# Three-stage decoder layer on one core: fold weights loaded during the last local step, folds back to back, and a last stage whose second halves are added by three engines

## Chip, cores and metric

One core of a Trainium2 chip runs the whole program. The metric is the time of one execution on the device, in microseconds (us); the profile is one execution recorded by the hardware profiler. The engines are TensorE (PE; its weight loads are the rows named PEld), VectorE (DVE), ScalarE (ACT), GpSimd (POOL) and SyncE (SP), each with its own instruction stream; rows with "q" behind the engine (SPq) are transfers that it issues.

## What is computed

A decoder layer over x (64 sequences of 64 tokens, 256 wide): three stages, each added to its input and normalised over the last axis.

```python
x = _layernorm(x + _L0_attn_ref(x, Wq, Wk, Wv, Wo))                 # 16 heads, window of 64 and 16 global tokens
x = _layernorm(x + _L0_xattn_ref(x, ctx, Wq, w_kc_q, w_kc_kv, W_qr, W_kr, Wo))
x = _layernorm(x + _L0_ffn_ref(x, ids, gate_w, gate_b, W1, W3, W2, Ws1, Ws3, Ws2))
...
q_hk = (hidden_q @ Wq.T).reshape(b, s, H, K)
q_big = jnp.einsum('bshk,hkq->bshq', q_hk, w_kc_q)
q_r = jnp.einsum('bshq,hqr->bhsr', q_big, W_qr)
k_r = jnp.einsum('bld,hdr->bhlr', kv_rope, W_kr)
scores = jnp.einsum('bhsr,bhlr->bhsl', q_r, k_r)
attn = jax.nn.softmax(scores, axis=-1)
ctx_c = jnp.einsum('bhsl,bld->bhsd', attn, kv_rope)
ctx_lat = jnp.einsum('bhsd,hkd->bshk', ctx_c, w_kc_kv)
out = ctx_lat.reshape(b, s, H * K) @ Wo.T
...
# ffn: per token the two best of 16 experts (128 places each), weighted, plus a shared expert
y = y_pairs.reshape(T, K, D).sum(axis=1)
shared = (gs * us).astype(xt.dtype) @ Ws2.T
return (y + shared).astype(x.dtype).reshape(shape)
```

## The kernel before, in words

`decoder_layer` calls three stages: `local_attention`, `latent_attention`, `mixture`. Each is a block of its own: five instruction streams written out by hand, ordered among each other by semaphores alone, and at the end of a block all engines meet before any of them begins the next. Nothing is scheduled by a planner; the order of the code is the order on each engine. Two pieces of on-chip memory, `carried` and `rows_ahead`, live through all stages.

**Local attention** runs 16 steps of 256 tokens (a loop of 14 between a written-out first and last). A step projects q and k of eight heads twice over, takes scores, softmax, mix and output, and ends with VectorE's residual add (line 633) and the normalised rows, which SyncE stores to the buffer x1 in device memory (`store`, line 218). Products in high and low halves ("hi", "lo") stand for full precision. Projection weights lie in `wqk_hi` and `wqk_lo`, which the last projections of the last step are the last to read (semaphore `qk_filled`).

**The folds.** The latent stage's weights are multiplied into each other before its loop, once:

- the first fold, still at the end of the local stage's TensorE stream (lines 462 and 464), multiplies W_qr and W_kr for each head; SyncE loads both behind the last score products (lines 262 and 263). ScalarE copies the result into `rows_ahead` and `carried` (line 580 and the line behind it);
- fold 1 (lines 1157 and 1159) multiplies `kcq_a` (128 rows) and `kcq_b` (64 rows) of w_kc_q with that, each head in four products: the two halves of 64 columns with `kcq_a`, then both with `kcq_b`. ScalarE copies it to `r2`, as 16 heads (line 1293);
- fold 2 (line 1168) multiplies `wq` with `r2`, in 64 products; ScalarE's copy is `wm_hi` (line 1295), and VectorE's remainder `wm_lo` (line 1436). Both are needed by the first projection (line 1094);
- fold 3 (line 1179) multiplies `kckv` and `woT`, 16 products of 256 columns, eight before and eight behind the transposes of the first inputs (lines 1044 and 1050). ScalarE copies it as `wn` high (line 1300), and VectorE its remainder (line 1442); the output products of the first steps need it.

All weights of folds 1 to 3 are loaded by SyncE in the new block (lines 914 to 919), `wq` and `woT` into `x2T`. Behind them, in the same queue, come the rope tables, the first rows of x (`x_nat`), the first of kv and the residual rows. Before the local block ends, SyncE waits until all rows of x1 are stored.

**Latent attention** then runs its own 16 steps; the results of the normalisation go to x2, and a copy to `summed`.

**Mixture** routes tokens, runs the shared expert over all of them and then 16 experts over 128 places each, and scatters the experts' rows into `summed`, which has two halves: one for each token's first choice, one for the second. The experts' outputs of one token come together in the **tail**, over eight groups of 512 tokens (GROUP = 4 rows of 128):

- SyncE loads both halves of a group (lines 1672 and 1673), the first over `x2T`, the second into one of three buffers in `carried` (SECONDS = 3); from the fourth group on it waits until a buffer's group has been added;
- GpSimd adds the halves (`add_halves`, line 1770), two groups ahead of the moments;
- TensorE computes the shared expert's last product (line 1806, 16 records a group), into one of four pairs of banks in turn (ROUND = 4);
- VectorE adds both (line 2082, into `y`, a ring of four groups in the dead `routing`), takes statistics of each row (lines 2086 and 2091), and turns mean and variance into minus the mean and the variance plus a small number (lines 2094 and 2097);
- GpSimd takes the power -0.5 (line 1780) and the shift (line 1782), ScalarE scales and shifts the four rows (line 1963), and SyncE stores the group (line 1678). SyncE's stores stand behind all of its loads. From the fifth group on, VectorE waits until the ring's buffer has been stored (`out_stored`).

The names on the rows of the trace are those buffers, with the stage's letter ahead (a_, l_, m_).

## Time and profile before

| | |
|---|---|
| median of 3 runs | 1556.28 us (1554.49 to 1556.94) |
| the profiled execution's own time | 1557.15 us |
| its span in the profile | 1555.3 us |
| TensorE busy | 95% |
| VectorE, ScalarE, GpSimd busy | 60%, 52%, 23% |
| instructions | 38529 |

The span is what the trace covers; the execution's own time is measured around it and is 1.9 us longer. The busy shares are means over all three stages. The local stage takes the span up to about 1006 us, the latent stage follows up to the routing of the mixture, and the tail is the last 53 us. A busy TensorE says that products are in flight, not that they run at full rate; what the granted clock was stands in a row of its own in the page.

### The profile page before, as it was taken

The page shows a single profiled execution, that of the slowest core. Times are in us where ns is not written, and L with a number is a line of the kernel's source. Part 1 is how long each engine was busy: PE and PEld are TensorE (multiplying, and loading weights), DVE is VectorE, ACT ScalarE, POOL GpSimd, SP SyncE. Part 2 cuts the span into 40 slices and gives each one's busy share as a digit, 9 for nine tenths or more (in the row PEclk, how much of TensorE's full clock was granted, in tenths as well). Part 3 has the DMA queues.
Part 4 walks back from the last instruction along what each step waited for, and adds up shares of the span by engine and source line. Part 5 has one row for each costly group of instructions (what it writes and reads, how often), then busy time and mean ns, then how long its engine had stood idle before and what let it go on. Part 6 is the DMA issues. An engine that isn't in the chain of part 4 may idle for free. (4 is left out here: it accounts for less than half of the span.)

```text
span 1555.3 us, 38529 instructions
## 1 busy us (share of the span) xinstructions
PE 1475.1 (95%) x15044; PEld 1406.3 (90%) x15044; DVE 932.0 (60%) x1723; ACT 805.2 (52%) x1414; POOL 364.4 (23%) x391
## 2 busy tenths in 40 slices
PE   7999999999999999999999999679999999978992
...
PEclk9999999999999999999999999869999999988996
...
GB/s 218 54 1 50 29 20 48 8 41 48 0 48 48 0 48 48 0 48 42 6 48 32 16 42 18 79 192 76 76 74 74 74 74 65 51 195 24 183 158 201
DMA packets 102288, 99.62 MB, mean 64 GB/s; under 512 B 27104, under 2 KB 95456, under 8 KB 102240
## 3 DMA queue, kind: packets, MB, share of 16 engines
...
## 5 line engine op out<-in xcount | busy, mean ns | idle before, releaser
L624 DVE TENSOR_TENSOR a_mix_lo<-a_ps_mix,a_mix_hi 128x512 fp32r<-128x512 f32 x256 | 174.2, 691 | 222.7 <-ACT a_mix_hi L503 222.5
L428 PE MATMUL a_ps_qk<-a_xT_hi,a_wqk_hi 128*128 128x256 f32 x1024 | 297.7, 291 | 2.1 <-POOL a_xT_lo L298 2.0
L428 PE MATMUL a_ps_qk<-a_xT_hi,a_wqk_lo 128*128 128x256 f32 x1024 | 289.4, 283 | 0.0
L428 PE MATMUL a_ps_qk<-a_xT_lo,a_wqk_hi 128*128 128x256 f32 x1024 | 289.0, 282 | 0.0
L384 PE MATMUL a_ps_out<-a_wvo,a_mix_lo 128*128 128x256 f32 x1024 | 285.9, 279 | 0.0
L382 PE MATMUL a_ps_out<-a_wvo,a_mix_hi 128*128 128x256 f32 x1024 | 285.9, 279 | 0.0
L383 PE MATMUL a_ps_out<-a_wvo,a_mix_hi 128*128 128x256 f32 x1024 | 285.5, 279 | 0.0
L475 ACT ACTIVATE carried<-a_ps_qk 128x512 f32<-128x512 f32 x256 | 152.7, 596 | 256.0 <-PE a_ps_qk L428 254.1
L503 ACT ACTIVATE a_mix_hi<-a_ps_mix 128x512 fp32r<-128x512 f32 x256 | 148.7, 593 | 174.8 <-PE a_ps_mix L368 174.1
L306 POOL TENSOR_TENSOR a_x_hl<-carried,a_x_hl 64x1024 fp32r<-64x1024 f32 x32 | 77.1, 2409 | 535.5 <-ACT a_x_hl L517 535.4
L428 PEld LDWEIGHTS a_ps_qk<-a_xT_hi,a_wqk_hi 128*128 128x128 f32 x1024 | 195.4, 191 | 4.6 <-issue 2.3
L428 PEld LDWEIGHTS a_ps_qk<-a_xT_lo,a_wqk_hi 128*128 128x128 f32 x1024 | 195.6, 191 | 0.0
L428 PEld LDWEIGHTS a_ps_qk<-a_xT_hi,a_wqk_lo 128*128 128x128 f32 x1024 | 195.5, 191 | 0.0
L383 PEld LDWEIGHTS a_ps_out<-a_wvo,a_mix_hi 128*128 128x128 f32 x1024 | 192.9, 188 | 0.0
L384 PEld LDWEIGHTS a_ps_out<-a_wvo,a_mix_lo 128*128 128x128 f32 x1024 | 192.6, 188 | 0.0
L382 PEld LDWEIGHTS a_ps_out<-a_wvo,a_mix_hi 128*128 128x128 f32 x1024 | 192.4, 188 | 0.0
L367 PE MATMUL a_ps_mix<-a_pT_hi,a_x_hl 128*128 128x256 f32 x512 | 139.1, 294 | 1.9 <-DVE a_mix_lo L624 1.2
L368 PE MATMUL a_ps_mix<-a_pT_lo,a_x_hl 128*128 128x256 f32 x512 | 132.7, 282 | 0.0
L592 DVE TENSOR_TENSOR a_s_sb<-a_ps_s,a_mask 128x512 f32<-128x512 f32 x64 | 44.0, 688 | 127.0 <-PE a_ps_s L337 126.8
L367 PEld LDWEIGHTS a_ps_mix<-a_pT_hi,a_x_hl 128*128 128x128 f32 x512 | 97.1, 190 | 12.5 <-issue 7.7
L616 DVE TENSOR_TENSOR a_pT_lo<-a_ps_s,a_pT_hi 64x512 fp32r<-64x512 f32 x128 | 87.8, 686 | 26.5 <-ACT a_pT_hi L489 24.5
L990 POOL TENSOR_TENSOR l_s_sb<-l_s_sb,l_inv_sum 128x512 f32<-128x512 f32 x64 | 68.0, 1084 | 133.6 <-DVE l_inv_sum L1386 133.6
...
## 6 DMA issues: line engine op xcount, KB each, us to landing
...
```

The costliest lines, as they stand in the source:

```text
L306: pool.tensor_tensor(x_hl[rows, 1 - e, :, :], x_raw[rows, :, :], x_hl[rows, e, :, :].bitcast(F32), ALU.subtract).then_inc(x_lo_done, 1)
L367: pe.matmul(dst, x_hl[:, e, 2 * p + b, cols], pT_hi[:, e, p, b, :, :], start=True, stop=False)
L368: last = pe.matmul(dst, x_hl[:, e, 2 * p + b, cols], pT_lo[:, e, p, b, :, :], start=False, stop=True)
L382: pe.matmul(ps_out[:, p, 0, :], mix_hi[:, j % RING, hp, :], wvo[:, k, 0, :], start=start, stop=False)
L383: pe.matmul(ps_out[:, p, 0, :], mix_hi[:, j % RING, hp, :], wvo[:, k, 1, :], start=False, stop=False)
L384: last = pe.matmul(ps_out[:, p, 0, :], mix_lo[:, j % RING, hp, :], wvo[:, k, 0, :], start=False, stop=stop)
L428: last = pe.matmul(dst, w, v[:, c, :], start=(n == 0), stop=(n == 3 * KC - 1))
L475: nc.scalar.activation(qk[:, hh, :, :], ps_qk[:, hh % 2, :, :], ACT.Copy).then_inc(qk_copied, 1)
L503: nc.scalar.activation(mix_hi[:, j % RING, :, :].rearrange("d h (b q) -> d h b q", b=2), src, ACT.Copy).then_inc(mix_hi_done, 1)
L616: dve.tensor_tensor(pT_lo[rows, e, p, :, :, :], src, pT_hi[rows, e, p, :, :, :].bitcast(F32), ALU.subtract).then_inc(pT_lo_done, 1)
L624: dve.tensor_tensor(lo, src, hi, ALU.subtract).then_inc(mix_lo_done, 1)
L990: pool.tensor_tensor(s_sb[:, half, p, :, :], s_sb[:, half, p, :, :], inv_sum[:, half, p, :].unsqueeze(2).to_broadcast([P, HS, SEQ]), ALU.m ...
```

## The change

In the handover from the local to the latent stage:

- `fold_weights` gives the weights of folds 1 to 3 places of their own, in memory that only `wqk_hi` and `wqk_lo` of the local stage use; the latent stage keeps them unused by others ("held");
- SyncE loads `kckv`, `woT`, `kcq_a`, `kcq_b` and `wq` in the last local step, behind W_qr and W_kr, after a wait for the last q and k products and ahead of the last store. The wait for the stores at the block's end goes; instead SyncE waits for them (`x_stored`) in the latent block, ahead of the first rows of x, and VectorE ahead of its first softmax. The tables and the first kv come ahead of that wait;
- fold 3 is done at the end of the local TensorE stream, in banks 4 to 7; to make this possible both stages share one allocation of the eight banks (`banks`);
- fold 1 takes 128 columns of weights in one product instead of two halves, into banks 0 and 1. Folds 1 and 2 follow each other, then the transposes and the first projection, with nothing between;
- ScalarE copies `wn` first, then `r2`, then `wm_hi`; VectorE takes the remainder of `wn` ahead of that of `wm`.

In the tail:

- all sixteen loads are issued at once, each second half into a place of its own (`second`: three in `carried`, five in `more`, where weights of experts lay);
- second halves are added by three engines: VectorE for groups 0 and 5, GpSimd for groups 1 to 4, TensorE for groups 6 and 7, by a product with the identity into the same bank;
- VectorE writes the sums over `first`, so the ring `y` and its wait are gone; its two small operations go to GpSimd, which has four small ones a group;
- ScalarE issues the stores itself. In the last group it normalises two rows and VectorE the other two, and each pair has a store of its own.

The diff, cut to what the prediction speaks of:

```diff
+def fold_weights(nc):
+    at = nc._sbuf_addr_for_side("left")
+    def early(name, shape):
+        nonlocal at
+        t = nc.alloc_sbuf_tensor_at("early_" + name, shape, F32, offset=at)
+        at += 4 * shape[1] * shape[2]
+        return t
+    wq, woT = early("wq", [P, HEADS, DIM]), early("woT", [P, HEADS, DIM])
+    at += 4 * (TOKENS // P * 2 * EXPERTS + PAIRS * DIM)
+    return wq, woT, early("kcq_a", [P, HEADS, P]), early("kcq_b", [QR, HEADS, P]), early("kckv", [P, HEADS, LATENT])
...
+            sp.wait_ge(qk_filled, HS * STEPS * UNITS)
+            w_kc_qT, Wq_next, w_kc_kv, WoT_next = folds_next
+            sp.dma_start(kckv_next[:, :, :], w_kc_kv.rearrange("h k d -> k h d")).then_inc(wn_in, 16)
+            sp.dma_start(woT_next[:, :, :], WoT_next.rearrange("(h k) d -> k h d", k=P)).then_inc(wn_in, 16)
+            for n in range(2):
+                some = slice(8 * n, 8 * n + 8)
+                sp.dma_start(kcq_a_next[:, some, :], w_kc_qT[some, 0:P, :].rearrange("h q k -> q h k")).then_inc(kcq_in[n], 16)
+                sp.dma_start(kcq_b_next[:, some, :], w_kc_qT[some, P:Q_RANK, :].rearrange("h q k -> q h k")) \
+                    .then_inc(kcq_in[n], 16)
+            sp.dma_start(wq_next[:, :, :], Wq_next.rearrange("(h k) d -> k h d", k=P)).then_inc(wq_in, 16)
             store(UNITS - 1)
-            sp.wait_ge(stored, 16 * UNITS)
             sp.wait_ge(packed_in, 6 * 16 * (EXPERTS + 1))
...
+            wq, woT, kcq_a, kcq_b, kckv = fold_places
+            pe.wait_ge(wn_in, 32)
+            pe.wait_ge(mix_lo_done, JOBS * STEPS * UNITS)
+            pe.wait_ge(x_added, PAIRS * UNITS)
+            for h in range(HEADS):
+                rows = slice(h % 2 * 64, h % 2 * 64 + 64)
+                last = pe.matmul(banks[rows, 4 + h // 4, h // 2 % 2 * DIM:(h // 2 % 2 + 1) * DIM], kckv[:, h, :],
+                                 woT[:, h, :], start=True, stop=True)
+            last.then_inc(folds_filled, 1)
...
+            load_kv(0, True)
+            sp.wait_ge(x_stored, 16 * UNITS)
             load_x(0, True)
-            load_kv(0, True)
             load_xres(0, True)
...
-                for rows in halves:
-                    pe.matmul(banks[rows, 4 + h // 8, at], kcq_a[:, h, rows], r1_a[:, h, :], start=True, stop=False)
-                for rows in halves:
-                    last = pe.matmul(banks[rows, 4 + h // 8, at], kcq_b[:, h, rows], r1_b[:, h, :],
-                                     start=False, stop=True)
+                pe.matmul(banks[:, h // 8, at], kcq_a[:, h, :], r1_a[:, h, :], start=True, stop=False)
+                last = pe.matmul(banks[:, h // 8, at], kcq_b[:, h, :], r1_b[:, h, :], start=False, stop=True)
             last.then_inc(folds_filled, 1)
...
+            pe.wait_ge(wm_lo_done, 1)
+            pe.wait_ge(consts, 5)
+            turn_inputs(0, True)
             project(0, 0, 0)
...
             act.wait_ge(folds_filled, 1)
+            nc.scalar.activation(wn[:, :, 0, :], banks[:, 4:8, :].rearrange("p n (k d) -> p (n k) d", k=2),
+                                 ACT.Copy).then_inc(wn_hi_done, 1)
...
+                sp.dma_start(first[:, g, :, :], halves[0, g, :, :, :]).then_inc(back_in[g], 16)
+                sp.dma_start(second(g), halves[1, g, :, :, :]).then_inc(back_in[g], 16)
+            sp.wait_ge(out_stored, 16 * (GROUPS + 1))
...
-                pool.wait_ge(moments_done, 3 * (g + 1))
+                pool.wait_ge(moments_done, g + 1)
                 if g >= 2:
                     pool.wait_ge(y_done, GROUP * (g - 1))
-                pool.tensor_tensor(rstd[:, i, :], mean_var[:, i, :, 1], power[:, :], ALU.pow).then_inc(rstd_done, 1)
-                pool.wait_ge(rstd_done, 2 * g + 1)
-                pool.tensor_tensor(shift[:, i, :], mean_var[:, i, :, 0], rstd[:, i, :], ALU.mult).then_inc(rstd_done, 1)
-                if g + 2 < GROUPS:
-                    add_halves(g + 2)
+                pool.tensor_tensor(var_eps[:, :], mean_var[:, i, :, 1], eps[:, :], ALU.add).then_inc(rstd_done, 1)
+                pool.tensor_tensor(neg_mean[:, :], mean_var[:, i, :, 0], minus[:, :], ALU.mult).then_inc(rstd_done, 1)
+                pool.wait_ge(rstd_done, 4 * g + 2)
+                pool.tensor_tensor(rstd[:, i, :], var_eps[:, :], power[:, :], ALU.pow).then_inc(rstd_done, 1)
+                pool.wait_ge(rstd_done, 4 * g + 3)
+                pool.tensor_tensor(shift[:, i, :], neg_mean[:, :], rstd[:, i, :], ALU.mult).then_inc(rstd_done, 1)
+                pool.wait_ge(rstd_done, 4 * g + 4)
+                if g + 2 < len(BY_GPSIMD):
+                    add_halves(BY_GPSIMD[g + 2])
...
+                        dst = down_bank(g, i)[:, k * DIM:(k + 1) * DIM]
                         for c in range(2):
-                            last = pe.matmul(down_bank(g, i)[:, k * DIM:(k + 1) * DIM], h_tiles[:, c, g, 2 * i + k, :],
-                                             w_down(0)[:, c, :], start=(c == 0), stop=(c == 1))
+                            last = pe.matmul(dst, h_tiles[:, c, g, 2 * i + k, :], w_down(0)[:, c, :],
+                                             start=(c == 0), stop=(c == 1 and g not in BY_TENSOR))
+                        if g in BY_TENSOR:
+                            pe.wait_ge(back_in[g], 32)
+                            last = pe.matmul(dst, ident[:, :], second(g)[:, 2 * i + k, :], start=False, stop=True)
                     last.then_inc(y_filled, 1)
...
-                act.wait_ge(rstd_done, 2 * g + 2)
-                for n in range(GROUP):
-                    row = y[:, g % ROUND, n, :]
+                act.wait_ge(rstd_done, 4 * g + 4)
+                mine = GROUP if g + 1 < GROUPS else GROUP // 2
+                for n in range(mine):
+                    row = first[:, g, n, :]
                     nc.scalar.activation(row, row, ACT.Identity, bias=shift[:, g % 2, n:n + 1],
                                          scale=rstd[:, g % 2, n:n + 1]).then_inc(y_done, 1)
+                act.wait_ge(y_done, GROUP * g + mine)
+                act.dma_start(out_groups[g, :, 0:mine, :], first[:, g, 0:mine, :]).then_inc(out_stored, 16)
+            act.wait_ge(last_done, GROUP // 2)
+            act.dma_start(out_groups[GROUPS - 1, :, GROUP // 2:GROUP, :], first[:, GROUPS - 1, GROUP // 2:GROUP, :]) \
+                .then_inc(out_stored, 16)
...
-                i, r = g % 2, g % ROUND
-                dve.wait_ge(halves_added, g + 1)
-                if g >= ROUND:
-                    dve.wait_ge(out_stored[i], 16 * ((g - ROUND) // 2 + 1))
+                i = g % 2
+                if g in BY_GPSIMD:
+                    dve.wait_ge(halves_added, BY_GPSIMD.index(g) + 1)
+                if g in BY_VECTOR:
+                    dve.wait_ge(back_in[g], 32)
+                    dve.tensor_tensor(first[:, g, :, :], first[:, g, :, :], second(g), ALU.add).then_inc(own_added, 1)
+                    dve.wait_ge(own_added, BY_VECTOR.index(g) + 1)
                 for n in range(2):
+                    some = first[:, g, 2 * n:2 * n + 2, :]
                     dve.wait_ge(y_filled, 2 * g + n + 1)
-                    dve.tensor_tensor(y[:, r, 2 * n:2 * n + 2, :], down_bank(g, n).rearrange("p (n d) -> p n d", d=DIM),
-                                      first[:, g, 2 * n:2 * n + 2, :], ALU.add).then_inc(all_added, 1)
+                    dve.tensor_tensor(some, down_bank(g, n).rearrange("p (n d) -> p n d", d=DIM), some, ALU.add) \
+                        .then_inc(all_added, 1)
                 for n in range(GROUP):
                     dve.wait_ge(all_added, 2 * g + n // 2 + 1)
-                    dve.bn_stats(stats[:, n, :], y[:, r, n, :]).then_inc(stats_done, 1)
+                    dve.bn_stats(stats[:, n, :], first[:, g, n, :]).then_inc(stats_done, 1)
                 dve.wait_ge(stats_done, GROUP * (g + 1))
                 if g >= 2:
-                    dve.wait_ge(rstd_done, 2 * g - 2)
+                    dve.wait_ge(rstd_done, 4 * g - 4)
                 for n in range(GROUP):
                     last = dve.bn_aggr(mean_var[:, i, n, :], stats[:, n, :])
                 last.then_inc(moments_done, 1)
-                dve.wait_ge(moments_done, 3 * g + 1)
-                dve.scalar_tensor_tensor(mean_var[:, i, :, :], mean_var[:, i, :, :], 1.0, sign[:, :, :],
-                                         ALU.mult, ALU.mult).then_inc(moments_done, 1)
-                dve.wait_ge(moments_done, 3 * g + 2)
-                dve.scalar_tensor_tensor(mean_var[:, i, :, 1], sign[:, :, 1], EPS, mean_var[:, i, :, 1],
-                                         ALU.mult, ALU.add).then_inc(moments_done, 1)
+            dve.wait_ge(rstd_done, 4 * GROUPS - 1)
+            for n in range(GROUP // 2, GROUP):
+                row, i = first[:, GROUPS - 1, n, :], (GROUPS - 1) % 2
+                dve.tensor_scalar(row, row, mean_var[:, i, n, 0:1], rstd[:, i, n:n + 1], ALU.subtract, ALU.mult) \
+                    .then_inc(last_done, 1)
```

**TensorE's instructions at the handover.** Before, from the end of the local stage (the first two rows are the first fold's last head) to the first projection; the rows left out repeat fold 1's two:

```order
L462 MATMUL a_ps_s<-carried 64x64 x2
L464 MATMUL a_ps_qk<-carried 64x64
L64 UNCONDITIONAL_BRANCH
L1034 UNCONDITIONAL_BRANCH
L1157 MATMUL l_banks<-rows_ahead,l_kcq_a 64x64 x2
L1159 MATMUL l_banks<-carried,l_kcq_b 64x64 x2
...
L1168 MATMUL l_banks<-l_r,x2T 64x64 x64
L1179 MATMUL l_banks<-x2T,l_kckv 64x256 x8
L1044 MATMUL l_banks<-l_ident,l_x_nat 128x128 x4
L1050 MATMUL l_banks<-l_ident,l_kv 128x128 x4
L1179 MATMUL l_banks<-x2T,l_kckv 64x256 x8
L1094 MATMUL l_banks<-l_xT_hi,l_wm_hi 128x256
```

The same stretch with the change:

```order
L486 MATMUL banks<-carried 64x64 x2
L488 MATMUL banks<-carried 64x64
L498 MATMUL banks<-early_woT,early_kckv 64x256 x16
L81 UNCONDITIONAL_BRANCH
L1055 UNCONDITIONAL_BRANCH
L1177 MATMUL banks<-rows_ahead,early_kcq_a 128x64
L1178 MATMUL banks<-carried,early_kcq_b 128x64
...
L1186 MATMUL banks<-l_r,early_wq 64x64 x64
L1065 MATMUL banks<-l_ident,l_x_nat 128x128 x4
L1071 MATMUL banks<-l_ident,l_kv 128x128 x4
L1115 MATMUL banks<-l_xT_hi,l_wm_hi 128x256
```

Fold 3 has moved ahead of the change of blocks (the two branches), whole; fold 1 has two products a head instead of four, still in turn from one weight matrix to the other; behind fold 2 come the transposes at once.

**SyncE's transfers at the handover, with the change** (`x` as a target is the last store of the local stage's rows; the two kcq rows come twice):

```order
L276 DMA carried<-xattn_W_qrT 64x16x192
L277 DMA carried<-xattn_W_krT 64x16x64
L281 DMA early_kckv<-xattn_w_kc_kv 128x16x64
L282 DMA early_woT<-xattn_WoT 128x16x256
L285 DMA early_kcq_a<-xattn_w_kc_qT 128x8x128
L286 DMA early_kcq_b<-xattn_w_kc_qT 64x8x128
...
L288 DMA early_wq<-xattn_Wq 128x16x256
L232 DMA x<-a_y_and_res 128x2x256
L81 UNCONDITIONAL_BRANCH
L911 UNCONDITIONAL_BRANCH
L941 DMA l_tables<-rope 64x2x64 x2
L923 DMA l_kv_in<-ctx 64x4x64 x2
```

The seven loads stood behind the branches before, `kcq` first and `woT` last; now they stand between the W_kr load and the last store, with `kckv` and `woT` first and `wq` last.

**VectorE in the tail, with the change** (group 0 whole, then the last two rows of the program; the rows between repeat group 0's four for each group, with the first of them in group 5 only):

```order
L2107 TENSOR_TENSOR x2T<-x2T,carried 128x1024
L2112 TENSOR_TENSOR x2T<-banks,x2T 128x512 x2
L2116 BN_STATS m_stats<-x2T 128x6 x4
L2121 BN_AGGR m_mean_var<-m_stats 128x2 x4
...
L2126 TENSOR_SCALAR x2T<-x2T,m_mean_var,m_rstd 128x256 x2
```

VectorE has gained the add of two halves in groups 0 and 5 and the normalisation of the last two rows, and has lost the two small operations behind the moments.

## Rows read from the trace of the kernel before

**Rows 1.** The page: the span, and the granted clock in 40 equal slices.

```profile
span 1555.3 us, 38529 instructions
...
PEclk9999999999999999999999999869999999988996
```

**Rows 2.** Windows of the handover; columns as the first line says.

```profile
core 0: us, PE busy (x) PEld busy (x) DVE busy (x) ACT busy (x) POOL busy (x), PEclk, DMA share, GB/s
1006.50:1015.40 8.90, 0.00 (x0) 0.00 (x0) 0.00 (x0) 1.68 (x2) 1.25 (x5) 0.70 0.73 174
1015.40:1028.70 13.30, 13.19 (x128) 9.37 (x128) 0.00 (x0) 0.00 (x0) 0.00 (x0) 0.50 1.10 291
1040.00:1044.60 4.60, 4.60 (x25) 2.61 (x25) 0.69 (x1) 2.35 (x4) 3.00 (x5) 0.63 0.28 80
1044.50:1047.30 2.80, 2.80 (x25) 2.80 (x24) 0.76 (x1) 2.37 (x2) 0.00 (x0) 1.00 0.09 21
```

**Rows 3.** Timeline of the handover: start, us, engine, line, out<-in, count [idle before <-releaser].

```profile
1003.77 0.41 DVE L633 TENSOR_TENSOR a_y_and_res<-a_ps_out,a_y_and_res 128x256 f32<-128x256 f32 x1
...
1006.26 1.02 ACT L580 ACTIVATE rows_ahead<-a_ps_s 128x1024 f32<-128x1024 f32 x1 [7.51 <-PE a_ps_qk L464]
...
1008.95 0.39 SPq L914 DMA_DIRECT2D l_kcq_a<-xattn_w_kc_qT  x1
...
1029.80 5.86 PE L1168 MATMUL l_banks<-l_r,x2T 128*64 128x64 f32 x128 [1.12 <-ACT l_r L1293]
...
1035.49 1.90 PE L1179 MATMUL l_banks<-x2T,l_kckv 128*64 128x256 f32 x16
1035.71 1.88 ACT L1295 ACTIVATE l_wm_hi<-l_banks 128x2048 fp32r<-128x2048 f32 x1 [5.96 <-PE l_banks L1168]
...
1039.96 0.66 PE L1044 MATMUL l_banks<-l_ident,l_x_nat 128*128 128x128 f32 x4 [2.58 <-DVE l_wm_lo L1436]
...
1041.29 0.69 DVE L1364 TENSOR_TENSOR l_xT_lo<-l_banks,l_xT_hi 128x512 fp32r<-128x512 f32 x1 [1.38 <-ACT l_xT_hi L1242]
...
1044.50 0.39 PE L1094 MATMUL l_banks<-l_xT_hi,l_wm_hi 128*128 128x256 f32 x1
```

**Rows 4.** SyncE's last load in the local stage: its issue, and that line's landings.

```profile
982.44 0.67 SPq L263 DMA_DIRECT2D carried<-xattn_W_krT  x1
...
DMA to landing us min/median/max: 7.4/7.4/7.4
```

**Rows 5.** Timeline of the tail, columns as in rows 3.

```profile
1502.39 0.33 SPq L1672 DMA_DIRECT2D x2T<-summed  x1
...
1507.52 2.35 POOL L1770 TENSOR_TENSOR x2T<-x2T,carried 128x1024 f32<-128x1024 f32 x1 [7.43 <-DMA carried<-summed]
...
1509.90 1.29 DVE L2082 TENSOR_TENSOR m_routing<-m_banks,x2T 128x512 f32<-128x512 f32 x2 [15.59 <-POOL x2T L1770]
...
1510.69 2.36 POOL L1770 TENSOR_TENSOR x2T<-x2T,carried 128x1024 f32<-128x1024 f32 x1 [0.82 <-DMA carried<-summed]
...
1512.54 0.38 DVE L2091 BATCH_NORM_AGGREGATE m_mean_var<-m_stats 128x2 f32<-128x6 f32 x4
...
1513.40 1.05 POOL L1780 TENSOR_TENSOR m_rstd<-m_mean_var,m_power 128x4 f32<-128x4 f32 x1 [0.34 <-DVE m_mean_var L2097]
...
1534.21 1.29 DVE L2082 TENSOR_TENSOR m_routing<-m_banks,x2T 128x512 f32<-128x512 f32 x2 [9.09 <-DMA out<-m_routing]
...
1550.17 2.07 ACT L1963 ACTIVATE m_routing<-m_routing,m_shift,m_rstd 128x256 f32<-128x256 f32 x4 [1.28 <-POOL m_shift L1782]
```

**Rows 6.** Windows of the tail, columns as in rows 2.

```profile
1504.00:1514.00 10.00, 10.00 (x45) 10.00 (x45) 4.00 (x14) 0.00 (x0) 5.31 (x3) 1.00 1.00 382
1525.70:1534.20 8.50, 1.06 (x5) 0.76 (x4) 0.00 (x0) 2.07 (x4) 3.00 (x3) 0.69 0.85 260
```

**Rows 7.** Two lines: count, shortest/median/longest ns, first and last start, shapes.

```profile
L1806 PE MATMUL m_banks<-carried,m_h_sh x128: 393/397/397, 1496.7 to 1526.4; 128*128 128x256 f32 x128
L2006 DVE TENSOR_TENSOR m_one_hot<-m_place_no,m_pos x8: 1210/1219/2075, 1415.3 to 1425.6; 128x1024 fp32r<-128x1024 f32 x8
```

**Rows 8.** DMA issues of the tail's stores: queue, count, KB each, median us to landing.

```profile
out<-m_routing SPq DMA_DIRECT2D x8, 512.0 KB, 2.6
```

128 lines of the change are left out of this document (52 added, 76 removed).

## The prediction

> **What bounds the kernel now.** I read the page first. The span is 1555.3 us, and TensorE's granted clock is full nearly everywhere; it sags around two thirds of the span, at seven eighths and at the very end [rows 1]. The change touches two places: the handover from the local to the latent attention (1003 to 1048) and the tail (from 1502). In the loops between them no instruction changes, so I cost them at nothing.
>
> The handover, by windows [rows 2] and the timeline [rows 3]: the last product of the local stage is done when ScalarE begins its copy at 1006.26. SyncE issues the first fold weights at 1008.95; TensorE stands still from 1006.5 to 1015.4 while they travel, at 174 GB/s and then at 291. The clock falls to 0.50 meanwhile, and fold 1 (kcq) runs its 128 records, 13.2 us, all at that clock. Then fold 2 (wq) at 1029.80 for 5.86 us, half of fold 3 at 1035.49, ScalarE's wm_hi from 1035.71 and VectorE's wm_lo beside it, the input transposes at 1039.96, the other half of fold 3, and the first projection at 1044.50.
>
> The tail, by the timeline [rows 5]: the first of the two halves' loads is issued at 1502.39, GpSimd adds group 0 at 1507.52 and VectorE takes it at 1509.90. From then VectorE sets the pace, until it waits 9.09 us for a store before group 4, at 1534.21: SyncE issues a store only after its last load, and that load waits for a buffer. From first load to end: 1555.3 - 1502.4 = 52.9 us.
>
> **The handover, part by part.**
> *Loads.* Seven transfers (6.3 MB) move behind the rope weights, of which the last is issued at 982.44 and lands 7.4 us later, at 989.8 [rows 4]. At 291 GB/s [rows 2] they take 22 us: kckv and woT are there at 999, kcq at 1004.5, wq at 1011.5. In that step only the last store is queued behind them, and lands at 1012 to 1013. The new wait x_stored holds back the load of the first x rows (behind it on SyncE: x_res and the later kv loads) and VectorE's first softmax; x lands near 1016, is needed at 1026, the softmax after 1030. Tables and kv queue behind the store as well and land near 1014, 12 us before the transposes that need them. All covered; without the cover each microsecond of wq beyond 1018 would cost one.
> *Fold 3* moves to the end of the local step. It needs woT (999) and the last residual add, which begins at 1003.77 [rows 3], so it follows the local stage's last product at 1006.1. 16 records took 1.90 us [rows 3], so 32 take 3.5: TensorE ends at 1009.7. Its copies on ScalarE and VectorE (2 us each, as wm's) lie beside fold 1.
> *The block change.* ScalarE's second copy is as long as its first, so it ended at 1008.3; the first issue came 0.65 later. I take 0.6: TensorE starts at 1010.3 instead of 1015.5.
> *Fold 1* has half the products, each with 128 columns of weights instead of 64. Bounds: 3.4 us and 13.2 [rows 2]. Low: fold 3's records of 256 columns come every 0.107 us at full clock (16 in 1.90 us [rows 3], less 0.2 for the last one's way through), side by side in half-width pairs, so four records of 64 columns, or one full-width product, take 0.107, and 32 take 3.4. High: unchanged. But fold 1 took 0.41 us for four records at half clock, where that rate gives 0.21; what sets it apart is that each head goes from 128 rows of weights (kcq_a) to 64 (kcq_b) and back. So a switch costs 0.2 us at half clock, 0.1 at full, and there are still 32 of each kind of product. I take 32 x (0.107 + 0.1) = 6.6 us at full clock, which TensorE keeps, being idle for only 0.6 us before. Fold 1 ends at 1017.0.
> The Trainium skill, "TensorEngine Tiling (Array Packing)", section Key Properties, says that changing the tiling mode drains the TensorE. By that rule halving the products saves nothing while the switches stay; without it fold 1 would be 3.4 us and the forecast 3.2 lower.
> *Copy and fold 2.* 1.1 us between the folds as before [rows 3], to 1018.1. Fold 2's 128 records of 64 columns take 3.4 at full clock and 0.4 to its reader: 1021.9.
> *The chain to the projection.* From wm_hi to the transposes it was 1039.96 - 1035.71 = 4.25: 1026.15. Fold 3's half covered part of that for TensorE; now it idles for all of it. An idle stretch from 1037.4 to 1039.96 [rows 3] was followed by one at 0.63 [rows 2], so I expect the half clock from about 1026. From the transposes to the end of xT_lo it was 2.0; at half clock 2.5: 1028.65, against 1044.50. That is 15.85 saved. The projection (24 products of 256 columns, 2.8 us at full clock [rows 2]; at half clock 5.1) and what follows it give back 2.5.
> The Trainium skill, "TensorE: Matmul & The Clock Gate", table Why this matters for your kernels, advises against leaving TensorE idle between bursts of matmuls. That rule speaks against setting the folds behind each other; here it would price the gap at the same 2.5.
> Net handover: **-13.3 us** (bounds: -4 with fold 1 and fold 2 at half clock, -18 with 3.4 us and no fall of the clock).
>
> **The tail, part by part**, from the same first load at 1502.4.
> *Loads.* All sixteen (8.4 MB) are issued at once. Before, the first group landed at 1507.5, the second at 1510.6 [rows 5]; at 382 GB/s [rows 6] a group takes 2.75 us, with gaps 2.85: group 7 at 1527.4. Each 0.5 MB store that cuts in costs 1.4: groups 6 and 7 at about 1526 and 1530.
> *Group times.* VectorE from its first add to the end of the moments: 1509.90 to 1512.92, 3.05 us. It loses two small operations and gains an add of its own in groups 0 and 5, 128x1024, 1.22 us by the nearest row [rows 7]. GpSimd keeps adds of 2.36 us for groups 1 to 4 and does four small operations per group, of which the power takes 1.05: 1.7 us in all.
> *Walk.* VectorE has group 0's moments at 1511.85. GpSimd: adds 1 and 2 by 1515.6, statistics of group 0 by 1517.3, add 3 by 1519.7, statistics of 1, add 4 by 1523.9. VectorE's moments: group 1 at 1516.2, 2 at 1519.3, 3 at 1522.9, 4 at 1527.0, 5 at 1531.4; 6 and 7 could be at 1534.5 and 1537.6. The wait of 9.09 us is gone: results go over the first halves, and ScalarE issues each store.
> *What is late next: TensorE.* Groups 6 and 7 get their second half through it, 24 records each instead of 16. A record takes 0.234 us at full clock (128 between 1496.7 and 1526.4 [rows 7]). It ends group 5 at 1519.2, waits for group 6's load until 1526, is at half clock by then, and has 20 records to do, the first dozen at half speed: 1533.3. Group 7: 24 x 0.234, 1538.9. VectorE's last add ends at 1539.6, the moments at 1541.4.
> *End.* GpSimd to the power 1542.9, shift 1543.1; two activations on ScalarE (1.1) beside two operations on VectorE; two issues (0.8); landing 2.0 (the larger ones took 2.6 [rows 8]); end of program 0.4: 1547.4.
> Net tail: 1547.4 - 1555.3 = **-7.9 us** (bounds: -4, if transfers bind; -11.6, with TensorE never late).
>
> **Sum:** 1557.15 (this execution's own time, 0.87 above the median of 1556.28) - 13.3 - 7.9 = 1535.95. Against the median: **1535 us**.
>
> **Rivals.**
> *A, fold 1 at half clock.* If its spaced products don't hold the clock, it takes 13.2 us and fold 2 2.4 more: 9 back, 1544. For it: in 13 us before, the clock never rose under them [rows 2]. Against: now they start at full clock after 0.6 us of idling. 0.13.
> *B, transfers bind the tail.* Loads and stores are 12.6 MB. At 382 GB/s that is 33 us, to 1536; at the 260 of the stretch where the last load and the first stores ran [rows 6], 48 us, to 1551: the tail gives 4, 1539. 0.15. The Trainium skill, "DMA: Bandwidth & Descriptors", section Issuing engines are not separate DMA queues, says that both queues run on the same 16 engines; by it ScalarE's stores take their time from SyncE's loads, as I assumed.
> *C, everything holds:* switches cost nothing, the clock stays, TensorE is never late: -18 and -11.6, 1527. 0.12.
> *D, slower than before.* The moved transfers crawl, and TensorE waits for wq. It decides from 1018 + 21 = 1039: 6.3 MB would have to take 49 us (128 GB/s) instead of 22. Then 1557 and more, say 1560. Against: the same seven ran at 291 [rows 2]. 0.03.
> *The forecast*, 1531 to 1539: 0.57.
>
> **How the numbers follow.** The range leaves out most of C, D and the upper end of A: 1528 to 1545. A measurement of this kernel tells 0.2% (3 us) from no change; only D and a sliver of doubt beside it give that or worse: faster 0.96, same 0.01, slower 0.03.
>
> **What would show it.** Right: TensorE idle under 1 us at the handover; fold 1 near 6.6 us at clock 1.00; 0.50 granted around the first projection, which starts 16 us earlier; no store wait in the tail; VectorE waiting for TensorE in groups 6 and 7. Wrong: fold 3 waiting for woT, or fold 2 for wq; fold 1 near 3.4 or 13 us; a tail under 41 or over 49 us.

## The result and the profile after

The changed kernel takes 1548.56 us (median of 7 runs, 1546.54 to 1551.18) against 1556.94 for the kernel before, run beside it. The ratio is 0.9945, with an interval of 0.9935 to 0.9956: 8.4 us faster, where 21 were forecast, and outside the range. The profiled execution has a span of 1546.8 us, 8.5 less than before.

The page, the two rows that answer to [rows 1]:

```profile
span 1546.8 us, 38427 instructions
...
PEclk8999999999999999999999999879999999988999
```

**The tail** gave more than forecast. From the first load to the end it took 1546.8 - 1504.7 = 42.1 us, against 52.9 before: 10.8 less, where 7.9 were forecast. Its timeline, columns as in [rows 3]:

```profile
1504.70 0.33 SPq L1690 DMA_DIRECT2D x2T<-summed  x1
...
1509.73 1.23 DVE L2107 TENSOR_TENSOR x2T<-x2T,carried 128x1024 f32<-128x1024 f32 x1 [12.94 <-DMA carried<-summed]
...
1516.10 1.29 DVE L2112 TENSOR_TENSOR x2T<-banks,x2T 128x512 f32<-128x512 f32 x2 [2.10 <-POOL x2T L1782]
...
1522.83 1.29 DVE L2112 TENSOR_TENSOR x2T<-banks,x2T 128x512 f32<-128x512 f32 x2 [0.82 <-POOL x2T L1782]
...
1526.95 1.29 DVE L2112 TENSOR_TENSOR x2T<-banks,x2T 128x512 f32<-128x512 f32 x2 [1.10 <-POOL x2T L1782]
...
1538.33 0.69 DVE L2112 TENSOR_TENSOR x2T<-banks,x2T 128x512 f32<-128x512 f32 x1 [0.73 <-PE banks L1826]
...
1542.34 0.73 DVE L2126 TENSOR_SCALAR x2T<-x2T,m_mean_var,m_rstd 128x256 f32<-128x256 f32 x2 [1.60 <-POOL m_rstd L1794]
```

The brackets are the reading: VectorE's wait of 9.09 us for a store [rows 5] has gone. What is left are 4.0 us of waits for GpSimd's adds in groups 1, 3 and 4, and 0.73 us for TensorE in group 7. The size of the gain is less sure than its cause: the same tail took from 39.9 to 44.1 us in nine profiles (this one and those of e2 to e9, which keep it), and the old one 52.9 and, in e1, 52.0.

**So all that lies ahead of the tail lost 2.3 us** (its first load is issued at 1504.70 instead of 1502.39), where 13.3 were to be gained. By place, all from these two profiles: the local stage's last output product starts 2.7 us later (1004.80 instead of 1002.07), from there to the first scores it is 2.2 us less (44.2 instead of 46.3), and from the first scores to the tail's first load 1.7 more (455.7 instead of 454.0). TensorE at the handover, by the timeline. The first row is fold 3 at the local stage's end; then a stretch early in fold 1, one late in it, its copy, fold 2 and the transposes:

```profile
1008.88 3.67 PE L498 MATMUL banks<-early_woT,early_kckv 128*64 128x256 f32 x32
...
1013.58 0.43 PE L1177 MATMUL banks<-rows_ahead,early_kcq_a 128*128 128x64 f32 x2
1013.95 0.43 PE L1178 MATMUL banks<-carried,early_kcq_b 64*128 64x64 f32 x2
...
1014.31 0.43 PE L1177 MATMUL banks<-rows_ahead,early_kcq_a 128*128 128x64 f32 x2
...
1020.64 0.69 PE L1177 MATMUL banks<-rows_ahead,early_kcq_a 128*128 128x64 f32 x2
1021.26 0.69 PE L1178 MATMUL banks<-carried,early_kcq_b 64*128 64x64 f32 x2
1021.88 0.69 PE L1177 MATMUL banks<-rows_ahead,early_kcq_a 128*128 128x64 f32 x2
...
1029.38 1.02 ACT L1306 ACTIVATE l_r<-banks 128x1024 f32<-128x1024 f32 x1 [14.65 <-PE banks L1178]
...
1030.46 5.86 PE L1186 MATMUL banks<-l_r,early_wq 128*64 128x64 f32 x128 [1.11 <-ACT l_r L1306]
...
1040.62 0.66 PE L1065 MATMUL banks<-l_ident,l_x_nat 128*128 128x128 f32 x4 [4.30 <-DVE l_wm_lo L1448]
```

Starts, not durations, give a product's price: a head's two products took 1014.31 - 1013.58 = 0.73 us early on and 1021.88 - 1020.64 = 1.24 later. So a product cost 0.364 us and then 0.62, where 0.207 was forecast. Windows show why it changed; columns as in [rows 2]:

```profile
1012.88:1017.60 4.72, 4.72 (x27) 3.84 (x27) 2.29 (x1) 1.85 (x1) 1.22 (x5) 1.00 0.44 113
1017.60:1029.30 11.70, 11.70 (x39) 9.44 (x38) 0.00 (x0) 0.00 (x0) 4.52 (x8) 0.50 0.18 53
1030.46:1036.32 5.86, 5.86 (x128) 5.72 (x128) 0.00 (x0) 0.00 (x0) 0.00 (x0) 0.64 0.01 3
1036.40:1040.60 4.20, 0.00 (x0) 0.00 (x0) 2.29 (x1) 1.84 (x1) 0.00 (x0) 1.00 0.00 0
...
1042.69:1048.90 6.21, 5.49 (x24) 5.20 (x24) 0.00 (x0) 2.20 (x4) 1.45 (x2) 0.54 0.20 57
```

The granted clock fell to half at 1017.60, in the middle of fold 1, although the row shows TensorE busy without a gap. Fold 1 took 16.5 us up to its copy (it was 13.2), and fold 2 its old 5.86. Then came the 4.2 us in which TensorE idles, and the first projection at half clock again.

### The profile page after: what moved, and what is told of

It reads as the page before. It is cut to its first block and busy times, and to the rows that moved or that the text cites. A ratio compares the mean times of both kernels' runs of the same rounds, so it can differ in the third digit from the quotient of the medians.

```text
span 1546.8 us, 38427 instructions
## 1 busy us (share of the span) xinstructions
PE 1486.2 (96%) x14996; PEld 1418.4 (92%) x14996; DVE 929.4 (60%) x1711; ACT 804.5 (52%) x1412; POOL 358.8 (23%) x403
## 5 line engine op out<-in xcount | busy, mean ns | idle before, releaser
L452 PE MATMUL banks<-a_xT_hi,a_wqk_hi 128*128 128x256 f32 x1024 | 298.3, 291 | 2.5 <-POOL a_xT_lo L322 2.3
L452 PE MATMUL banks<-a_xT_hi,a_wqk_lo 128*128 128x256 f32 x1024 | 290.1, 283 | 0.0
L452 PE MATMUL banks<-a_xT_lo,a_wqk_hi 128*128 128x256 f32 x1024 | 289.7, 283 | 0.0
L406 PE MATMUL banks<-a_wvo,a_mix_hi 128*128 128x256 f32 x1024 | 286.2, 279 | 0.0
L408 PE MATMUL banks<-a_wvo,a_mix_lo 128*128 128x256 f32 x1024 | 286.2, 279 | 0.0
L407 PE MATMUL banks<-a_wvo,a_mix_hi 128*128 128x256 f32 x1024 | 285.8, 279 | 0.0
L452 PEld LDWEIGHTS banks<-a_xT_hi,a_wqk_hi 128*128 128x128 f32 x1024 | 196.2, 192 | 5.0 <-issue 2.7
L452 PEld LDWEIGHTS banks<-a_xT_lo,a_wqk_hi 128*128 128x128 f32 x1024 | 196.3, 192 | 0.0
L452 PEld LDWEIGHTS banks<-a_xT_hi,a_wqk_lo 128*128 128x128 f32 x1024 | 196.2, 192 | 0.0
L407 PEld LDWEIGHTS banks<-a_wvo,a_mix_hi 128*128 128x128 f32 x1024 | 193.3, 189 | 0.0
L408 PEld LDWEIGHTS banks<-a_wvo,a_mix_lo 128*128 128x128 f32 x1024 | 193.0, 188 | 0.0
L406 PEld LDWEIGHTS banks<-a_wvo,a_mix_hi 128*128 128x128 f32 x1024 | 192.7, 188 | 0.0
```

Source lines behind the costliest of these rows:

```text
L406: pe.matmul(ps_out[:, p, 0, :], mix_hi[:, j % RING, hp, :], wvo[:, k, 0, :], start=start, stop=False)
L407: pe.matmul(ps_out[:, p, 0, :], mix_hi[:, j % RING, hp, :], wvo[:, k, 1, :], start=False, stop=False)
L408: last = pe.matmul(ps_out[:, p, 0, :], mix_lo[:, j % RING, hp, :], wvo[:, k, 0, :], start=False, stop=stop)
L452: last = pe.matmul(dst, w, v[:, c, :], start=(n == 0), stop=(n == 3 * KC - 1))
```

## Experiments

Two theories on fold 1 were open from here. **S**: each change of the row count (128 rows of kcq_a, 64 of kcq_b) costs TensorE time. **W**: weights of 128 columns cost more than two halves of 64 side by side. Ratios are to the kernel before, run beside each version, with 95% intervals.

**e1, the changed handover alone.** Edit: `mixture` of before in the changed kernel, in the shared banks:

```diff
-        banks = ctx.enter_context(nc.psum_tensor("m_banks", [P, 8, 512], F32))
```

> The changed handover with the tail of before. In the changed kernel's trace the tail took 42.1 us from its first load to the end, against 52.9 before, so the tail gave 10.8, and all that lies ahead of it lost 2.3. Theory 1 (the handover is worth about nothing, and the 2.3 us are the clock at other places): 1556 us, ratio 0.998 to 1.001, first product of fold 1 some 5.3 us behind the last product of the first fold, first scores product of the latent stage within 1 us of the same distance from the local stage's end as in the changed kernel. Theory 2 (the moved transfers cost the local stage something): 1558 to 1560, slower than before.

1558.14 us against 1558.13, ratio 1.0006 (0.9997 to 1.0016), as theory 1 has it. The handover alone is worth nothing that can be measured: the interval leaves it a gain of 0.5 us at most.

**e2, fold 1 in halves**, as before:

```diff
-                pe.matmul(banks[:, h // 8, at], kcq_a[:, h, :], r1_a[:, h, :], start=True, stop=False)
-                last = pe.matmul(banks[:, h // 8, at], kcq_b[:, h, :], r1_b[:, h, :], start=False, stop=True)
+                for rows in halves:
+                    pe.matmul(banks[rows, h // 8, at], kcq_a[:, h, rows], r1_a[:, h, :], start=True, stop=False)
+                for rows in halves:
+                    last = pe.matmul(banks[rows, h // 8, at], kcq_b[:, h, rows], r1_b[:, h, :],
+                                     start=False, stop=True)
```

> The changed kernel, with fold 1 in halves of 64 columns again (four products a head, interleaved as before). Theory W (a full-width weight matrix costs more than two halves side by side): 0.41 us for a pair of halves at half clock as in rows 2, against 0.617 for a full-width product in the changed kernel, and about 0.24 at full clock against 0.364; fold 1 takes 10 to 13 us instead of 16.1, and the kernel 3 to 6 us less: 1543 to 1546. Rival (width costs nothing, the order does): 0.617 again, no change.

1540.10 us, ratio 0.9893 (0.9877 to 0.9909). Timeline of fold 1, early and late:

```profile
1013.73 0.34 PE L1178 MATMUL banks<-rows_ahead,early_kcq_a 128*64 128x64 f32 x4
1014.00 0.33 PE L1180 MATMUL banks<-carried,early_kcq_b 64*64 64x64 f32 x4
1014.26 0.34 PE L1178 MATMUL banks<-rows_ahead,early_kcq_a 128*64 128x64 f32 x4
...
1020.30 0.48 PE L1178 MATMUL banks<-rows_ahead,early_kcq_a 128*64 128x64 f32 x4
1020.71 0.48 PE L1180 MATMUL banks<-carried,early_kcq_b 64*64 64x64 f32 x4
1021.12 0.48 PE L1178 MATMUL banks<-rows_ahead,early_kcq_a 128*64 128x64 f32 x4
```

A pair of halves took (1014.26 - 1013.73) / 2 = 0.264 us at full clock and 0.41 at half; the one wide product that replaced it took 0.364 and 0.62. Halving the count of products made fold 1 dearer: W holds. Up to its copy fold 1 took 10.7 us here and 16.5 in the changed kernel. The kernel gained more than the 3 to 6 us expected: 8 by the ratios.

**e3, full width, grouped.** Eight products with kcq_a, then eight with kcq_b, in place of the loop that takes both for each head:

```diff
+            for n in range(2):
+                pe.wait_ge(kcq_in[n], 32)
+                for h in range(8 * n, 8 * n + 8):
+                    at = slice(h % 8 * LATENT, (h % 8 + 1) * LATENT)
+                    pe.matmul(banks[:, n, at], kcq_a[:, h, :], r1_a[:, h, :], start=(h == 8 * n), stop=False)
+                for h in range(8 * n, 8 * n + 8):
+                    at = slice(h % 8 * LATENT, (h % 8 + 1) * LATENT)
+                    last = pe.matmul(banks[:, n, at], kcq_b[:, h, :], r1_b[:, h, :], start=False, stop=(h == 8 * n + 7))
```

> The changed kernel, with fold 1 at full width, but eight products with kcq_a and then eight with kcq_b, so that the count of weight rows changes 3 times instead of 31. Theory S (each change of the row count drains the engine): a product takes 0.107 to 0.12 us at full clock and 0.21 to 0.24 at half, fold 1 takes 3.5 to 7.5 us instead of 16.1, and the kernel 8 to 14 us less: 1535 to 1541. Theory W (the full-width weights cost it): a product stays at 0.36 and 0.62, fold 1 at 16.

1542.44 us, ratio 0.9912 (0.9897 to 0.9928), short of the 1535 to 1541 of theory S. Fold 1 up to its copy took 10.4 us, between what S alone (3.5 to 7.5) and W alone (16) expected. The clock fell in the third row below.

```profile
1011.91 1.97 PE L1177 MATMUL banks<-rows_ahead,early_kcq_a 128*128 128x64 f32 x16 [0.33 <-PEq L81]
1013.81 2.00 PE L1180 MATMUL banks<-carried,early_kcq_b 64*128 64x64 f32 x16
1015.74 3.02 PE L1177 MATMUL banks<-rows_ahead,early_kcq_a 128*128 128x64 f32 x16
1018.68 3.67 PE L1180 MATMUL banks<-carried,early_kcq_b 64*128 64x64 f32 x16
```

**e4, halves, grouped.** The same loops with `for rows in halves`.

> As the run before, in halves of 64 columns. Theory S: 0.107 us for a pair of halves at full clock, fold 1 3.5 to 7.5 us, the same as grouped at full width. Theory W alone: 0.24 and 0.41 for a pair, fold 1 10 to 13 us.

1534.67 us, ratio 0.9857 (0.9837 to 0.9876).

```profile
1013.24 1.35 PE L1178 MATMUL banks<-rows_ahead,early_kcq_a 128*64 128x64 f32 x32 [0.33 <-PEq L81]
1014.52 1.15 PE L1182 MATMUL banks<-carried,early_kcq_b 64*64 64x64 f32 x32
1015.60 1.15 PE L1178 MATMUL banks<-rows_ahead,early_kcq_a 128*64 128x64 f32 x32
1016.68 1.15 PE L1182 MATMUL banks<-carried,early_kcq_b 64*64 64x64 f32 x32
```

A row here holds eight heads. Its length less 0.2 us for the last record's way through, as the prediction reckoned, gives 0.22 us for a wide product and 0.118 for a pair of halves. Both theories hold, and their prices add up at full clock:

| us for a head's product with one matrix, full clock | in turn | grouped | a change costs |
|---|---|---|---|
| one product of 128 columns | 0.364 (after) | 0.222 (e3) | 0.14 |
| two halves side by side | 0.264 (e2) | 0.118 (e4) | 0.15 |

Wide against halves costs 0.10 in either column. The starts give the same without that 0.2. The second row of e3 began 1.90 us behind the first, the last of e4 1.08 behind the third, each time eight products and one change. With a product and a change at 0.364 and 0.264 in turn, that makes 0.22 and 0.14 for e3, and 0.117 and 0.15 for e4.

Grouping changed two things more. Taken in turn, a head's second product adds at once into the place that its first has just written; grouped, seven others come between, and only the first product of a bank carries the start flag. No run parts these from the row count. Against the first stands that the two records of each product of e3, which write one place, followed each other every 0.11 us all the same.

Fold 1 up to its copy took 16.5 us after the change and 4.6 in e4. That is more than the table's 32 x 0.246 = 7.9, because in e4 the clock did not fall: it stayed at 1.00 through fold 2, whose 128 records then took 3.9 us instead of 5.86. This holds over all profiles with fold 3, whole or half, ahead of fold 1: the clock fell inside fold 1 in the five in which it is taken in turn or at full width (the changed kernel, e1, e2, e3, e12), and held through folds 1 and 2 in the six in which it is grouped in halves (e4, e6, e8 to e11).

**e5, the changed tail alone**: `mixture` of the changed kernel in the kernel before.

> The changed tail with the handover of before. If the two parts add up (changed kernel 0.9945, changed handover alone 1.0006), the tail alone is at 0.994, 1548 us, and the tail takes 41 to 44 us from its first load to the end. Its local stage is that of before, so its profile is a second look at it: theory L1 (the moved transfers make the local stage longer) expects the last output product of the local stage near 1002 as in the profile of before; theory L2 (where the clock falls varies from execution to execution) expects it anywhere from 1001 to 1005.

1546.95 us, ratio 0.9935 (0.9917 to 0.9953), the tail 42.5 us. The tail carries the whole measured gain. The local stage's last products, in the kernel before, in e5 (the same local code) and in the changed kernel; the second time is the start of the last one:

```profile
L384 PE MATMUL a_ps_out<-a_wvo,a_mix_lo x1024: 276/280/415, 59.6 to 1002.1; 128*128 128x256 f32 x171
```

```profile
L384 PE MATMUL a_ps_out<-a_wvo,a_mix_lo x1024: 276/280/415, 61.0 to 1004.9; 128*128 128x256 f32 x171
```

```profile
L408 PE MATMUL banks<-a_wvo,a_mix_lo x1024: 276/280/415, 60.7 to 1004.8; 128*128 128x256 f32 x171
```

L2 holds. The stage's last output product started between 1001.1 and 1006.0 in the 14 profiles: 1001.1 is e9's, with half of fold 3 and all moved transfers in it, 1002.07 that of before and 1004.9 that of e5, whose local code is the same. In the stretch 30 to 35 us the mean granted clock was 0.66 in e5 and in the changed kernel and 1.00 in the profile of before, and around 980 to 994 the half clock lasted 10.2 or 13.7 us. So the profile of before was an execution with an early local stage, and 2.7 us of the difference between the two profiles belong to that.

The stretch from the first scores to the tail's first load, where the loops are the same in all versions, varies in the same way. It took 452.6 to 452.8 us in e5, e7, e8 and e10, 454.0 and 454.4 in the kernel before and e11, and 455.5 to 456.4 in e1 to e4, e6, e9 and e12; the half clock in it lasted 20.5 us in the first four, 24 in the two, and 27 to 31 in the rest. A hundred microseconds of it, from 320 us behind the first scores, in e8 and in e4 (clock 0.90 and 0.85):

```profile
1354.37:1454.37 100.00, 88.70 (x401) 60.18 (x402) 55.32 (x98) 38.62 (x80) 43.03 (x62) 0.90 0.41 130
```

```profile
1355.54:1455.54 100.00, 89.23 (x382) 61.30 (x383) 55.18 (x96) 36.93 (x76) 40.71 (x60) 0.85 0.39 126
```

The changed kernel is the exception, with 455.7 us at 24 us of half clock; its 1.7 us over before stand in the experts' part (52.6 us from the first to the last copy of their rows, where all other profiles have 50.6 to 50.9). All seven profiles with the whole of fold 3 ahead of the block change are among the long ones and both with the old handover are not, so it stays open whether the changed handover shifts where the clock falls later on, or chance did it.

**e6, the stretch behind fold 2 covered.** On e4, fold 3 a second time, its result unused:

```diff
             last.then_inc(folds_filled, 1)
+            pe.wait_ge(wn_lo_done, 1)
+            for h in range(HEADS):
+                rows = slice(h % 2 * 64, h % 2 * 64 + 64)
+                pe.matmul(banks[rows, 4 + h // 4, h // 2 % 2 * DIM:(h // 2 % 2 + 1) * DIM], kckv[:, h, :],
+                          woT[:, h, :], start=True, stop=True)
             pe.wait_ge(wm_lo_done, 1)
```

> Fold 1 in halves and grouped as in run e4, and fold 3 done a second time behind fold 2 (its results are thrown away), so that TensorE works while ScalarE and VectorE make wm high and low. Theory G (the idle stretch behind fold 2 costs the clock, and the clock costs 2.3 us on the way from the first projection to the first scores): the clock stays full, projection to scores takes 3.9 us as before instead of 6.2, and the kernel 2 to 2.5 us less than e4: 1532. Rival (the stretch is paid for by waits, the clock costs nothing): no change against e4.

1533.66 us, ratio 0.9839 (0.9821 to 0.9857), against 0.9857 for e4: 2.8 us by the ratios, though the intervals overlap. The windows are sharper. The stretch and the first projection in e4, then in e6:

```profile
1022.90:1027.20 4.30, 0.01 (x1) 0.00 (x0) 2.29 (x1) 1.88 (x1) 1.55 (x3) 1.00 0.03 7
...
1029.30:1035.40 6.10, 5.46 (x24) 5.17 (x24) 0.00 (x0) 2.29 (x4) 1.45 (x2) 0.55 0.20 57
```

```profile
1021.70:1026.00 4.30, 3.60 (x38) 2.13 (x33) 2.20 (x1) 1.88 (x1) 1.56 (x3) 1.00 0.01 4
...
1028.20:1032.00 3.80, 3.12 (x24) 2.92 (x24) 0.00 (x0) 2.21 (x4) 1.46 (x2) 1.00 0.33 92
```

From projection to scores 3.9 us instead of 6.3. Idling was paid for behind the idle stretch, as the prediction's term of 2.5 said.

**e7, fold 3 whole behind fold 2**, and **e8, half of it there.** On e4; the ScalarE and VectorE copies of wn go back behind those of the inputs. The loop at the local stage's end goes in e7 and becomes `range(8)` in e8, and behind fold 2 stands, in e8:

```diff
+            for h in range(8, HEADS):
+                rows = slice(h % 2 * 64, h % 2 * 64 + 64)
+                last = pe.matmul(banks[rows, 4 + h // 4, h // 2 % 2 * DIM:(h // 2 % 2 + 1) * DIM], kckv[:, h, :],
+                                 woT[:, h, :], start=True, stop=True)
+            last.then_inc(folds_filled, 1)
```

> As e4, with fold 3 whole behind fold 2 instead of at the local stage's end. Block change about 1.7 us earlier (ScalarE's second copy ends then), and the stretch behind fold 2 covered: -4 against e4, 1531, if the clock stays full. Rival: with 2.5 us of idling at the block change and 3.3 us more of it than in e4, the clock falls, folds 1 and 2 take twice their time (8 us more): 1538 to 1540.

1532.49 us, ratio 0.9838 (0.9822 to 0.9855). Both happened: the block change came earlier, and the clock was at half from 1010.0 for 13.7 us, under folds 1 and 2. With fold 1 this cheap, that costs less than I had put down for the rival: folds 1 and 2 took 4.9 us more than in e4, not 8. The projection to the scores took 3.9 us.

> As e4, with eight of fold 3's products at the local stage's end and eight behind fold 2: block change 1.4 us earlier, and half of the stretch behind fold 2 covered. If half a cover keeps the clock: -3.7 against e4, 1531; if not, -1.4.

1529.15 us, ratio 0.9815 (0.9793 to 0.9838): 0.0042 less than e4, 6.5 us, though the widest interval of all. In its profile half a cover did not keep the clock, which fell at 1025.9, and from the local stage's last product to the first scores it took 28.4 us, against 30.4 in e4. That makes 2.0 us of the gain. The spans of the two profiles differ by 5.4 us, and 3.2 of these stand between the first scores and the tail's first load (452.7 against 455.9), 1.1 in the tail, with 0.9 lost in the local stage. These three stretches vary between executions, as e5 showed, so only the 2.0 us are shown to be the edit's.

**e9, e8 with its eight products behind fold 2 done twice over** (`for h in 2 * list(range(8, HEADS))`).

> As e8, with the eight products of fold 3 behind fold 2 done twice over (the same result in the same place), so that TensorE works through the whole stretch in which ScalarE and VectorE make wm high and low. In e8 the clock still fell there, for 6.8 us, and the first projection to the first scores took 5.7 us; in e6, with that stretch covered, 3.9. Theory G: 3.9 us here too, 1.8 less than e8: 1527.5. Rival (what kept the clock in e6 was fold 3 at the local stage's end, not the cover): no change against e8.

1530.82 us, ratio 0.9832 (0.9817 to 0.9847). The profile shows what theory G expects: 3.9 us from projection to scores. The times do not show a gain over e8. In e10 and e11, with the same handover, the clock fell for 3.4 us, at 1027.2, in e10 and not at all in e11. So the cover seems to make the fall rarer or shorter (half clock for 6.8 us in e8, none in e9 and e11, 3.4 in e10), and 1 to 2 us of it is below what these runs can tell.

**e10, in the tail TensorE's shared products of groups 6 and 7 before its wait for their second halves.** On e9, `down(g)` leaves out the product with the identity, and behind the loop:

```diff
+            def add_by_tensor(g):
+                pe.wait_ge(back_in[g], 32)
+                for i in range(2):
+                    for k in range(2):
+                        last = pe.matmul(down_bank(g, i)[:, k * DIM:(k + 1) * DIM], ident[:, :],
+                                         second(g)[:, 2 * i + k, :], start=False, stop=(k == 1))
+                    last.then_inc(y_filled, 1)
```

> As e9, and in the tail TensorE does the shared expert's products of groups 6 and 7 before it waits for their second halves. The prediction's step (TensorE is late next) says that the last group's add waits for TensorE: in the changed kernel VectorE waited 0.73 us there. Expected: that wait gone, tail 0.7 to 0.9 us shorter, total within the noise: 1526 to 1528.

1527.82 us, ratio 0.9813 (0.9799 to 0.9827); tail 40.3 us in its profile. A step of 3 us was not expected. In the profiles of the changed kernel and of e2 to e9 the same tail took from 39.9 to 44.1 us, 44.1 in e9, and VectorE's wait for TensorE goes with it: none in e7 (39.9 us), 0.6 to 0.8 in the changed kernel, e2 and e3 (40.9 to 42.1), 2.0 to 2.8 in e4, e5, e6 and e8 (42.5 to 43.7), 3.8 in e9. In e10 it is gone, so the 0.73 us that the expectation took from one profile was one of its lower values. The times make the step likely and not certain, since the intervals of e9 and e10 overlap.

**e11, VectorE adds groups 0 and 3, GpSimd 1, 2 and 4, TensorE 5, 6 and 7**, on e10.

> As e10, with VectorE's own adds in groups 0 and 3, GpSimd's in 1, 2 and 4 and TensorE's in 5, 6 and 7. VectorE loses its waits for GpSimd in groups 3 and 4 (0.82 and 1.10 us in the changed kernel) and one add is moved to where it would wait: last moments 2.5 us earlier than in the changed kernel, tail 39.5 us from the first load instead of 42.1; 1 to 2 us less than e10.

1527.30 us, ratio 0.9810 (0.9796 to 0.9825); tail 40.8 us. No gain over e10: the expectation of 1 to 2 us missed. The waits for GpSimd in groups 3 and 4 are gone, but VectorE now waits 0.8 us for TensorE in group 5, and 1.4 in group 3 until GpSimd has used the moments of two groups before. This is the fastest version, 0.981 of before and well below the changed kernel's 0.9945, with e10 level with it.

**e12, all second halves added by GpSimd**, in the changed kernel:

```diff
-    BY_VECTOR, BY_TENSOR = (0, 5), (6, 7)
-    BY_GPSIMD = (1, 2, 3, 4)
+    BY_VECTOR, BY_TENSOR = (), ()
+    BY_GPSIMD = tuple(range(8))
```

> The changed kernel, with all second halves added by GpSimd as before; the loads at once, the places, ScalarE's stores and the last group's two engines stay as changed. GpSimd then takes 4.15 us a group (add 2.36 and four small operations), 34.7 us from the first load to its last add, and the tail 45 us instead of 42.1: 1551 to 1552, ratio 0.9965. So of the 10.8 us that the tail gave, 8 would come from the stores' and loads' order and 3 from the three engines. Rival (GpSimd's adds were the bound): tail over 50 us.

1550.16 us, ratio 0.9955 (0.9942 to 0.9968). GpSimd's adds, by the timeline:

```profile
1516.46 2.37 POOL L1782 TENSOR_TENSOR x2T<-x2T,carried 128x1024 f32<-128x1024 f32 x1
...
1520.60 2.37 POOL L1782 TENSOR_TENSOR x2T<-x2T,m_more 128x1024 f32<-128x1024 f32 x1
...
1524.73 2.37 POOL L1782 TENSOR_TENSOR x2T<-x2T,m_more 128x1024 f32<-128x1024 f32 x1
```

One group every 4.13 us, and a tail of 45.3 (45 expected); VectorE waited for GpSimd in each of the eight groups. By these two profiles 7.6 of the tail's 10.8 us came from loads at once, sums in place and stores by ScalarE, and 3.2 from sharing the adds out. The split is rough: the times put the sharing at 1.6 us (0.9955 against 0.9945) with intervals that overlap, and 4.2 us lie between the shortest and the longest profile of the same tail.

## Why the prediction was wrong

Point by point, each time counted from the local stage's last product (1002.07 before, 1004.80 after), so that the early profile drops out:

- **Loads: right.** All weights were there in time; nothing in the handover waited for one. Rival D did not happen.
- **Fold 3 and the block change: right.** Fold 1 began 8.1 us behind the last product; 8.2 was forecast, and before it had been 13.4.
- **Fold 1: the step that failed.** The forecast took 0.107 us for a full-width product, from fold 3's rate, plus 0.1 for a change of the row count. A wide product takes 0.222 by itself (e3) and a change 0.14, so 0.364: 5.0 us too little over 32 products. The error was to carry a rate from half-width weights, of which two are loaded side by side, to full-width ones. Fold 3's row was silent on it, since all of its weights are half wide. Another row shown was not: the first projection's 24 records of full-width weights took 2.80 us at full clock, with weight loads busy for all of it [rows 2]. That is 0.117 us a record with 256 moving columns, and e3's came every 0.111 with 64, so a quarter of the moving columns saved next to nothing. And the bound was blind with it: 13.2 us was taken as the upper end, "unchanged", and 16.5 came. Fewer and wider products were never priced as a loss.
- **The clock: failed behind it.** "Which TensorE keeps, being idle for only 0.6 us" looked at idling alone. The clock fell at 1017.60 under gapless but sparse work: 4.9 us more in fold 1, and 2.0 in fold 2. In e4, where fold 1 is dense and the idle time ahead of it the same 0.33 us, the sentence comes true. Rival A had this, with a chance of 0.13.
- **The sum of these** is 5.0 + 4.9 + 2.0 = 11.9, and 13.3 - 11.9 leaves 1.4. From last output product to first scores it was 46.3 before (45.2 in e5) and 44.2 after, a gain of 1 to 2 us.
- **The local stage and the loops: a term put at nothing.** "In the loops between them no instruction changes, so I cost them at nothing." The profile of the changed kernel has 2.7 us more in the local stage and 1.7 more between the first scores and the tail. The first is a spread between executions (e5). Of the second that is not shown: e1's times leave the handover no more than 0.5 us, less than the 1 to 2 that its own stretch gained, so something may give the rest back.
- **The rest of the chain: right.** From fold 2's first record to the transposes 10.16 us, as before, when fold 2 ran at half clock too; half clock around the first projection, and 2.4 us for it (6.3 against e6's 3.9) where 2.5 was forecast.
- **The tail: right in mechanism, 2.9 us too small.** The wait for the store went; TensorE was the last to be waited for. The forecast had TensorE at half clock for a dozen records from 1526 on; the half clock lasted 3.4 us, and TensorE's wait for group 6's second half ended 21.9 us behind the first load, where 23.6 was forecast. The last moments came 3 us earlier, counted from the first load. How late TensorE is varies (VectorE waited 0 to 3.8 us for it in nine profiles of this tail, see e10), so part of the 2.9 is the luck of this profile. Rival B did not happen.
- **The rivals.** A is the nearest: half clock in fold 1, with a chance of 0.13. But it left fold 1 at 13.2 us and came to 1544. The bound of -18, which rival C uses, is a slip: 13.3 and 3.2 for fold 1 and 2.5 for the clock make 19.0. It changes C's 1527 to 1526, and nothing else.

In e3 a record of 128 weight columns came every 0.111 us at full clock, with 128 rows of weights as with 64: the trace agrees. The Trainium skill, "TensorEngine Tiling (Array Packing)", section Key Properties, says that different tiles load weights and multiply in parallel; the pair of halves in e4, 0.118 us for what takes 0.222 in one piece, agrees too. The load time by the Trainium skill, "TensorE: Matmul & The Clock Gate", section LDWEIGHTS, taken twice for the two records of a full-width product, gives an estimate of 0.21 us: twice the forecast's base. The drain at a change of the tiling mode, from the Trainium skill, "TensorEngine Tiling (Array Packing)", section Key Properties, stood in the forecast with 0.1 us; the table shows 0.14.

Had fold 1 been in halves and grouped, the forecast's own handover would have come: in e4 the projection starts 24.1 us behind the last product, where 26.6 was forecast, and the first scores 30.4, where 33.0 was.
